# Every second chunk load of pass 1 issued by GpSimd in place of SyncE

### Which function is being tuned?

```python
def _L0_gnn_ref(t, x, A, alpha, W, b):
    A_prime = a * A                      # and (1 - a) added on the diagonal
    inv_deg = 1.0 / A_prime.sum(axis=1)
    x = inv_deg[:, None] * A_prime @ x
    return jax.nn.relu(x @ W.T + b)

def _L1_gnn_ref(x, A, W1, b1, W2, b2, sigma, k):
    # _lap_mul(A, x) = d * (A @ (d * x)), d = 1 / sqrt(row sums of A)
    z = jax.nn.leaky_relu(_lap_mul(A, x) @ W1 + b1, negative_slope=0.1)
    S = jnp.exp(-jnp.sqrt(d2 + 1e-10) / (2.0 * sigma))   # d2: squared distances of the rows of z
    S = jnp.where(ranks < k, S, 0.0)                     # the 4 nearest rows alone
    return _lap_mul(S + A, x) @ W2 + b2

x = _layernorm(x + _L0_gnn_ref(...))
x = _layernorm(x + _L1_gnn_ref(...))
```

### What was edited?

From the 17th chunk of pass 1 on (k of 272 or more), every chunk with odd k is loaded by a DMA that GpSimd issues. That is 60 of the 120 chunks from there to the end of the pass; the others stay with SyncE. GpSimd's loads wait for the same event, the subtraction of both halves of the chunk that held the slot, and signal semaphores of their own (`p_in`). The waiting engines ask `chunk_is_in(k)` for the semaphore and its count.

```diff
--- before.py
+++ after.py
@@ -83,14 +83,16 @@
     AT2 = [2, 2, 3, 3, 4, 4, 5, 5, 5, 5, 6, 6, 6, 6, 8, 8, 9, 9]
 
 
-    slot_of, slot_old, slot_no, had, uses = [], [], [], {}, [0] * SLOTS
+
+    by_pool = [ph == 1 and k % 2 == 1 and k >= NB * NB + 16 for k, (ph, _, _) in enumerate(chunks)]
+    slot_of, slot_old, slot_no, had, uses = [], [], [], {}, {(s, q): 0 for s in range(SLOTS) for q in (False, True)}
     for k in range(len(chunks)):
         e = CHE - CH1
         slot_of.append(k % SLOTS if k < CH1 else (k - CH1) % 2 if k < CHE else (2, e % 2, 1 - e % 2)[(k - CHE) % SLOTS])
         slot_old.append(had.get(slot_of[k]))
         had[slot_of[k]] = k
-        uses[slot_of[k]] += 1
-        slot_no.append(uses[slot_of[k]])
+        uses[slot_of[k], by_pool[k]] += 1
+        slot_no.append(uses[slot_of[k], by_pool[k]])
 
     BEGUN = [3, 7]
 
@@ -210,6 +212,7 @@
         x_ps = pb("x_ps", [P, IB], f32)
 
         a_in = [sem(f"a_in{s}") for s in range(SLOTS)]
+        p_in = [sem(f"p_in{s}") for s in range(SLOTS)]
         alpha_in, w0_in, w_in, b_in = sem("alpha_in"), sem("w0_in"), sem("w_in"), sem("b_in")
         x_in, xn_in = sem("x_in"), [sem(f"xn_in{s}") for s in range(XP)]
         made, less_made, halves = sem("made"), sem("less_made"), sem("halves")
@@ -238,6 +241,9 @@
         v2hi_done, v2lo_done = sem("v2hi_done"), sem("v2lo_done")
         got_in, s_done, res_in = [sem(f"got_in{s}") for s in range(GOTS)], sem("s_done"), [sem(f"res_in{s}") for s in range(2)]
 
+        def chunk_is_in(k):
+            return (p_in if by_pool[k] else a_in)[slot_of[k]], 16 * slot_no[k]
+
         def lo_is_done(g):
             return (lop_done if on_pool[g] else lo_done), lo_no[g]
 
@@ -301,7 +307,7 @@
             load_x(0)
             for k in range(CH1):
                 phase, b, c = chunks[k]
-                if k + SLOTS < CH1:
+                if k + SLOTS < CH1 and not by_pool[k + SLOTS]:
                     load_a(k + SLOTS)
                 at = 2 * k
                 for bb in range(NB):
@@ -461,7 +467,7 @@
             pool.wait_ge(halves, 2)
 
             def fold_rows(k):
-                pool.wait_ge(a_in[slot_of[k]], 16 * slot_no[k])
+                pool.wait_ge(*chunk_is_in(k))
                 wait(pool, rs_done, k - 1)
                 nc.gpsimd.tensor_tensor(fold[k % 2][:, :, :], a_nat[slot_of[k]][:, :, 0:IB // 2],
                                         a_nat[slot_of[k]][:, :, IB // 2:IB], ALU.add).then_inc(folded, 1)
@@ -486,6 +492,14 @@
                         find_rstd(ep0, E0 * b + 20, b)
             find_d(NB - 1)
             find_rstd(ep0, E0 * (NB - 1) + 20, NB - 1)
+
+            for k in range(CH1):
+                if by_pool[k]:
+                    pool.wait_ge(*lo_is_done(2 * slot_old[k]))
+                    pool.wait_ge(*lo_is_done(2 * slot_old[k] + 1))
+                    for s in range(ATS):
+                        pool.wait_ge(at_out[s], 16 * ((sts[G0] - s + ATS - 1) // ATS))
+                    pool.dma_start(a_nat[slot_of[k]][:, :, :], at_dram[chunks[k][1] * NB + chunks[k][2]]).then_inc(p_in[slot_of[k]], 16)
 
 
             pool.wait_ge(mm_done, G1)
@@ -598,7 +612,7 @@
                     act.wait_ge(tr_done, trs[g] + 1)
                     src = t_ps[trs[g] % 2][:, :, :]
                 else:
-                    act.wait_ge(a_in[slot_of[k]], 16 * slot_no[k])
+                    act.wait_ge(*chunk_is_in(k))
                     src = a_nat[slot_of[k]][:, 2 * (g % 2):2 * (g % 2) + 2, :]
                 nc.scalar.activation(a_hi[split_of[g]][:, :, :], src, ACT.Copy).then_inc(hi_done, 1)
 
@@ -1013,7 +1027,7 @@
                 k, n = g // 2, trs[g]
                 if not natural[k]:
                     return
-                pe.wait_ge(a_in[slot_of[k]], 16 * slot_no[k])
+                pe.wait_ge(*chunk_is_in(k))
                 if n >= 2:
                     old = tr_step[n - 2]
                     pe.wait_ge(*lo_is_done(old))
```

### What does the profiler show before the change?

The page is one execution under the profiler, slowest core; times in us unless marked ns, Lnnn a source line. Parts: engine busy times, 40 slices in busy tenths (PEclk is TensorE's granted clock), DMA queues, the critical chain, the costliest instruction groups (busy, mean ns, idle before and its releaser), DMA issues.

```text
span 3945.3 us, 49961 instructions
## 1 busy us (share of the span) xinstructions
PE 3693.2 (94%) x18242; PEld 3017.1 (76%) x18242; DVE 2885.9 (73%) x2322; ACT 2614.1 (66%) x3028; POOL 2077.6 (53%) x1503
## 2 busy tenths in 40 slices
PE   6889999999999999999998999999999999967887
PEld 5777778888888888777776788888888888746665
DVE  5777777666666665788887987778777787846776
ACT  5776666666666555577766788888878777743443
POOL 3444444434433333100001578888888888858886
PEclk8999999999999999999999999999999999988988
DMA  9999999999999999888980345555544545566775
GB/s 328 386 378 369 371 364 360 348 343 346 341 328 318 313 306 299 314 325 329 346 328 19 111 151 187 187 185 187 183 174 176 174 175 173 191 242 239 281 266 206
DMA packets 359683, 1050.08 MB, mean 266 GB/s; under 512 B 29232, under 2 KB 81904, under 8 KB 309264
## 3 DMA queue, kind: packets, MB, share of 16 engines
q1 hardware_dynamic: 277520, 761.63, 57.4%
q10 hardware_dynamic: 73728, 268.47, 17.2%
q0 software_dynamic: 8192, 16.79, 1.3%
HBM read 740.75 MB, written 306.02 MB: 265 GB/s over the span
## 4 chain that ended last, share of the span: by engine, by line
PE 66%; POOL 10%; DMA 8%; DVE 7%; issue 4%; ACT 3%; SPq 1%; POOLq 0%; DVEq 0%; ACTq 0%
PE acc L1039 10%; PE t_ps L1025 10%; PE acc L1041 9%; PE acc L1040 9%; POOL sc L577 8%; PE t_ps L1141 5%; PE t_ps L1143 5%; PE t_ps L1142 5%; PE t_ps L1150 4%; DMA a_nat<-in_adj_dram 4%; DMA a_nat<-at_scratch 3%; DVE a_lo L796 3%; PE x_ps L1049 3%; PE x_ps L1047 3%; PE x_ps L1048 3%
## 5 line engine op out<-in xcount | busy, mean ns | idle before, releaser
L603 ACT ACTIVATE a_hi<-a_nat 128x1024 fp32r<-128x1024 f32 x784 | 826.9, 1058 | 484.1 <-PE acc L1041 368.6
L466 POOL TENSOR_TENSOR fold<-a_nat 128x1024 f32<-128x1024 f32 x256 | 617.9, 2414 | 966.9 <-DVE rparts L802 942.8
L796 DVE TENSOR_TENSOR a_lo<-t_ps,a_hi 128x1024 fp32r<-128x1024 f32 x512 | 625.0, 1222 | 540.0 <-ACT a_hi L603 539.7
L528 POOL TENSOR_TENSOR a_lo<-a_nat,a_hi 128x1024 fp32r<-128x1024 f32 x342 | 822.9, 2409 | 195.6 <-ACT a_hi L603 192.3
L1039 PE MATMUL acc<-a_hi,v_hi 128*128 128x512 f32 x1888 | 815.8, 432 | 103.0 <-DVE a_lo L796 97.2
L609 ACT ACTIVATE a_t<-t_ps 128x1024 f32<-128x1024 f32 x512 | 526.3, 1028 | 568.5 <-PE t_ps L1025 416.9
L1041 PE MATMUL acc<-a_lo,v_hi 128*128 128x512 f32 x1888 | 753.2, 399 | 0.0
L1040 PE MATMUL acc<-a_hi,v_lo 128*128 128x512 f32 x1888 | 749.7, 397 | 0.0
L981 DVE MAX8 rparts<-sc 128x8 f32<-128x8192 f32 x64 | 556.4, 8693 | 261.6 <-ACT sc L728 261.6
L728 ACT ACTIVATE sc<-t_ps 128x1024 f32<-128x1024 f32 x512 | 524.3, 1026 | 200.2 <-PE t_ps L1150 143.3
L796 DVE TENSOR_TENSOR a_lo<-a_nat,a_hi 128x1024 fp32r<-128x1024 f32 x442 | 536.5, 1222 | 121.6 <-ACT a_hi L603 116.2
(11 more groups left out here) (109 smaller groups left out, 4710.9 us busy)
## 6 DMA issues: line engine op xcount, KB each, us to landing
a_nat<-at_scratch SPq DMA_DIRECT2D x392, 1024.0 KB, 5.1
a_nat<-in_adj_dram SPq DMA_DIRECT2D x256, 1024.0 KB, 9.7
at_scratch<-a_t ACTq DMA_DIRECT2D x512, 512.0 KB, 6.8
u_scratch<-u_sb SPq DMA_DIRECT2D x95, 256.0 KB, 2.0
y<-u_scratch SPq DMA_DIRECT2D x64, 256.0 KB, 2.7
term<-in_x_dram SPq DMA_DIRECT2D x16, 256.0 KB, 11.4
x_scratch<-y SPq DMA_DIRECT2D x16, 256.0 KB, 9.7
term<-x_scratch SPq DMA_DIRECT2D x64, 64.0 KB, 1.7
```

The costliest lines, as they stand in the source:

```text
L466: nc.gpsimd.tensor_tensor(fold[k % 2][:, :, :], a_nat[slot_of[k]][:, :, 0:IB // 2], a_nat[slot_of[k]][:, :, IB // 2:IB], ALU.add).then_inc ...
L528: nc.gpsimd.tensor_tensor(a_lo[split_of[g]][:, :, :], a_nat[slot_of[g // 2]][:, 2 * (g % 2):2 * (g % 2) + 2, :], a_hi[split_of[g]][:, :, : ...
L603: nc.scalar.activation(a_hi[split_of[g]][:, :, :], src, ACT.Copy).then_inc(hi_done, 1)
L796: nc.vector.tensor_tensor(a_lo[split_of[g]][:, :, :], src, a_hi[split_of[g]][:, :, :], ALU.subtract).then_inc(lo_done, 1)
```

### How long did it take before?

| what | value |
| --- | --- |
| time, median of 3 runs | 3960.55 us (3959.9 to 3962.01) |
| profiled execution: time, span | 3947.14 us, 3945.3 us |
| PE, DVE, ACT, POOL busy, whole span | 94%, 73%, 66%, 53% |
| granted TensorE clock, mean | 0.979 |
| DMA, whole span | 1050.08 MB, mean 266 GB/s |
| queue of SyncE's loads and stores (q1), share of 16 engines | 57.4% |
| software queue (q0), share of 16 engines | 1.3% |

### What was expected?

The prediction took the refill loop of one slot in pass 1 to bound the kernel, not TensorE. 60 loads, each 0.7 us later, over three slots make 14 us, counted as 11 us: 3972 us, range 3945 to 3995.

### Did it help?

The edit hardly moved the run time (+0.28%).

The kernel with the change took 3970.97 us (median of 19 runs, 3958.27 to 3984.26), the kernel before 3959.61 us (19 runs, 3945.32 to 3978.99). The ratio is 1.0028, with a 95% interval of 1.0016 to 1.0041: slower by about 11 us.

A forecast was written before the change was run, and what follows sets the result against it.

The forecast's parts named there:

- the loop of a slot: Pass 1: load 4.8, rounding 1.06, two subtractions of 1.22 us; 8.3 us over three slots, 2.8 us a chunk against 3.2 measured.
- TensorE's 97% busy share: Pass 1: TensorE counts as about 97% busy at granted clock 1.00, yet is not what ends the waits.
- 0.7 us: Each of the 60 GpSimd loads in pass 1 should land about 0.7 us later.
- GpSimd builds its descriptors in software: Issue of the 60 loads: GpSimd's nearest row, a gather of 128 rows, takes 1.05 us, SyncE's issue 0.32 us.
- the condition for a refill stays: Slot loop of pass 1: the change removes nothing from it; bytes, slots and the condition for a refill stay.
- 60 x 0.7 / 3 = 14 us: Pass 1: 60 GpSimd loads, each about 0.7 us later, spread over three slots, cost 14 us.
- 11 us after some is hidden: Pass 1: of the 14 us, 11 us counted, since delay is hidden where a block's end holds the loop up anyway.
- Two queues on the same engines: Loads of pass 1: two queues sharing the engines deliver the older of two overlapping loads later than one queue; no size given.
- The other side: Pass 1: loads escape SyncE's partial sums and fill half the idle DMA time: 19 us less, about 3941; over 0.2% faster: 0.24.

The follow-up runs named there:

- the second one timed like it: The stretch with SyncE alone passing 26 met waits ahead of each of the same 60 loads, against the kernel before: 382.73 us; ratio 1.0002 (0.9990 to 1.0014).

### Why was the prediction right, and where its reason was not?

The main cause: a load that GpSimd issues starts late in a loop that has little room for it. SyncE begins a load 0.07 us after the subtraction that frees the slot, GpSimd 0.52 us after it, and from there its load takes at least 0.2 us longer to land. With GpSimd's waits cut from five to one the issue began after 0.29 us and the kernel took 1.0004 (0.9993 to 1.0014) of the time of before, where the change takes 1.0028 (1.0016 to 1.0041). With SyncE alone, its 120 loads held back by 0.60 us each, the stretch of those loads (from the rounding of chunk 272 to the last subtraction of chunk 391) lasted 399.33 us against 383.35 us, with no load by GpSimd in it; the time of that kernel rose by 6.5 us (-0.4 to 13.5).

**What bounds the stretch.** The prediction named the loop of a slot (load, rounding, two subtractions; 8.3 us over three slots) against TensorE's 97% busy share. Right: the stretch grew by 14.2 us while DVE and ACT did the same work, at a granted clock of 1.00, and ACT's wait for loads went from 40.8 to 78.9 us. TensorE's busy time stayed nearly the same, 371.55 and 375.01 us for the same matmuls, and its share fell from 97% to 94%, so the 97% was no proof that it set the pace. The loop is not the whole of it: its 8.3 us stand against 9.58 us for a turn of a slot, and ACT still waited 51.2 us for TensorE in the kernel before and 32.8 us with the change. Such waits are where a late load is partly hidden.

**How late a load is.** Predicted 0.7 us; measured 0.65 us at best and 0.75 us on average, from the end of the subtraction to the landing (the average with landings estimated from the DMA packets). This size was right, but the step behind it failed. It was taken as "GpSimd builds its descriptors in software", 1.05 us by the row of a gather less SyncE's 0.32 us; that two other amounts add up to about the same is luck. The issue of a plain 1 MB load took only 0.53 us, 0.21 us more than SyncE's. The larger part, 0.45 us, lies ahead of the issue, between the end of the wait and its start, and 0.23 us of it is owed to the waits as the change wrote them: two for the subtractions and three for stores that were over long ago. The prediction said that the condition for a refill stays, and overlooked that it matters who asks for it: SyncE has four waits for each load in the code and began 0.07 us after the last subtraction, GpSimd has five and began after 0.52 us. That a software queue is slower to start is right: the Trainium skill, "DMA: Bandwidth & Descriptors", section "Latency and other measured facts", gives about 1 us to the first byte for the software queue and about 0.6 us for a hardware queue. The trace agrees in direction, with the issue's 0.53 against 0.32 us and the landing 0.2 to 0.4 us later; what stood ahead of the issue is on top of it here.

**What it costs.** Predicted 60 x 0.7 / 3 = 14 us, and 11 us after some is hidden. Measured: 14.2 us in the stretch of one execution, and 11 us (6 to 16) in the time of the kernel. That a late start costs its time times the loads, divided by three slots, is borne out by the stretches as an upper bound: with 0.23 us taken from each of 60 loads the stretch fell by 4.2 us (4.6 by the rule), from each of 120 by 7.0 us (9.2 by the rule). With all 120 loads in one queue, counted by how much later the average load landed (0.86 us by GpSimd with five waits, 0.59 us with one wait, 0.67 us by SyncE held back), the stretch lost 0.6 of what the rule gives each time: 21.1 of 34 us, 14.1 of 24, 16.0 of 27. So about four tenths are hidden. By the same share the 60 GpSimd loads of the change, 0.75 us late, cost 9 us of its 14.2 (an estimate). The rest goes with SyncE's own loads, which landed 0.3 us late (60 x 0.3 / 3 x 0.6 = 4 us), and with chance. So the agreement of 14 with 14.2 us is in part luck.

The time of the kernel follows the stretch in sign, but not in size: in four other kernels (60 loads by ACT, 60 and 120 by GpSimd with one wait, 120 by SyncE held back) the stretch grew by 8 to 10 us more than the whole. The stretch of the kernel before, and the second one timed like it, are of executions at least 11 us faster than the median of their kernel, and no trace shows how long the stretch is in a slower one. This stays open; what the whole times show by themselves is that five waits in place of one cost about 9 us with 60 loads and about 14 us with 120.

**Two queues on the same engines.** The prediction named this as a smaller cost in the same direction. It is not the main one: with all 120 loads by GpSimd, hence one queue, the kernel lost 20 us, nearly twice as much; with the 60 loads on ACT's hardware queue it took 1.0001 (0.9988 to 1.0015) of the time of before. But it does seem to cost a little. The median SyncE load landed after 5.5 us in the change (4.8 before), and after 5.0 us in both other kernels with two queues; averaged over all 60 loads and counted from the subtraction it landed 0.3 us later than before in the change and 0.2 us later in the other two, while two kernels whose loads all start on time in one queue differ by 0.06 us. For ACT's queue the stretch grew by 7.9 us, 3.6 of them by late starts; the rest, 4 us, is the size at stake, from one execution. The time of the kernels does not resolve it, and that the second queue is the reason is not shown. The Trainium skill, "DMA: Bandwidth & Descriptors", section "SWDGE vs HWDGE vs iDMA", says that each DMA engine takes turns between the queues. Later landings of loads issued on time would fit that; no run here shows the turns, and the nearly equal shares of the two queues in the change (43.8% and 43.0%) only say that they moved nearly equal amounts (66.20 and 62.92 MB).

**The other side.** Loads that no longer stand behind SyncE's other work, and 10% of idle DMA time to fill, were to bring 19 us. None of it shows: in the change the DMA share fell from 0.90 to 0.87, and with the 60 loads on ACT's hardware queue, which start with little or no delay, the kernel was at most 5 us faster than before (1.0001, 0.9988 to 1.0015). SyncE spent most of its time waiting for a slot to be released (230.8 of 280 us in the kernel before), and a second queue releases none.

### What carries over to other kernels?

Where a buffer is refilled only once it has been read, the time from the release to the landing counts, divided by the number of buffers, and less what other waits hide (about four tenths here); work it out from the end of the releasing instruction, since the printed time from issue to landing leaves out what stands ahead of the issue (0.45 us here, more than what came after). Another queue can be expected to help where a load stands ready and finds the queue taken; idle DMA time with every buffer in use was no such sign here. If GpSimd must issue a load in such a loop, take waits that are met long before out of the loop and leave one wait with the DMA: here, with every second load by GpSimd, that cut the start from 0.52 to 0.29 us and the ratio from 1.0028 to 1.0004.

### What did the runs show of the hardware that was not expected?

- GpSimd begins a DMA later than SyncE after the same event even behind a single wait, 0.29 against 0.07 us, and with five waits after 0.52 us, though the other waits were met long before. On SyncE the same kind of met waits, even 26 of them, moved nothing: its loads began after 0.07 us, because they were passed ahead of the wait for the subtraction.
- GpSimd's issue of a plain load of 1 MB takes 0.53 us, half of the 1.05 us of its gather of 128 rows. A gather is thus a poor price for a plain load.
